# Dividing attention contexts, not probabilities, by the row sums in seven of eight head pairs

## What was changed

In the first seven pairs the probabilities stay unnormalized and are transposed as soon as their exponential is there. After the last unit of such a pair VectorE takes the reciprocals of the pair's row sums, each repeated 64 times, into the upper half of buffer 0 of Pb. In slot 0 of the next pair TensorE transposes these four 128x128 blocks into psPV, and VectorE multiplies the pair's contexts by them. What writes psPV next waits for that multiplication. The last pair is computed as before.

```diff
             def transposes(n, u):
-                pe.wait_ge(norm_done, val(n, UNITS, u + 1))
+                if n < PAIRS - 1:
+                    pe.wait_ge(exp_done, val(n, UNITS, u + 1))
+                else:
+                    pe.wait_ge(norm_done, u + 1)
...
+            def spread_rinv(n):
+                pe.wait_ge(rinv_done, n + 1)
+                pe.wait_ge(ctx_done, val(n + 1, GROUPS, 0))
+                for t in range(OWN):
+                    last = pe.transpose(psPV[:, t * P:(t + 1) * P], Pb[:, 0, HALF + t * P:HALF + (t + 1) * P], identf[:, :])
+                last.then_inc(rinv_spread, 1)
...
# v_transposes, gate_row, late_columns (and context_hi of the first seven pairs):
-                    pe.wait_ge(ctx_done, val(pair, GROUPS, 0))
+                    pe.wait_ge(ctx_scaled, pair)
...
# TensorE, slot j of pair n
                     if j < UNITS:
                         scores(n, j)
+                    if j == 0 and n:
+                        spread_rinv(n - 1)
...
             def exps(n, u):
                 act.wait_ge(max_done, val(n, UNITS, u + 1))
+                if n and u == 0:
+                    act.wait_ge(rinv_done, n)
+                if n and u == 2:
+                    act.wait_ge(rinv_spread, n)
...
+            def invert_all(n):
+                dve.wait_ge(exp_done, val(n, UNITS, UNITS))
+                dve.wait_ge(tp_done, val(n, CHUNKS, CHUNK0[UNITS - 1]))
+                spread = Pb[:, 0, HALF:S].rearrange("p (t h d) -> p h t d", t=OWN, d=D)
+                dve.reciprocal(spread, rowsum[:, :].rearrange("p (h t o) -> p h t o", t=OWN, o=1).broadcast_to([P, 2, OWN, D])
+                               ).then_inc(rinv_done, 1)
+
+            def scale_contexts(n):
+                dve.wait_ge(rinv_spread, n + 1)
+                dve.wait_ge(ctx_done, val(n + 1, GROUPS, 0))
+                dve.tensor_tensor(ctxT[:, :, n, :], ctxT[:, :, n, :], psPV[:, :].rearrange("p (t q) -> p t q", q=P),
+                                  ALU.mult).then_inc(ctx_scaled, 1)
...
# VectorE, slot j of pair n
-                    if 1 <= j < UNITS + 1:
+                    if 1 <= j < UNITS + 1 and n == PAIRS - 1:
                         invert(n, j - 1)
                     if j < UNITS:
                         row_max(n, j)
+                    if j == 0 and n:
+                        scale_contexts(n - 1)
...
-                    if 1 <= j < UNITS + 1:
+                    if 1 <= j < UNITS + 1 and n == PAIRS - 1:
                         normalize(n, j - 1)
                     if 2 <= j < UNITS + 2:
                         pt_lo(n, j - 2)
+                    if j == UNITS + 1 and n < PAIRS - 1:
+                        invert_all(n)
```

More of the change, by code:

```diff
@@ L331, in attention_phase @@
             sem("scores_done"), sem("max_done"), sem("exp_done"), sem("norm_done"), sem("rinv_done"))
+        rinv_spread, ctx_scaled = sem("rinv_spread"), sem("ctx_scaled")
         tp_done, pthi_done, ptlo_done = sem("tp_done"), sem("pthi_done"), sem("ptlo_done")
@@ L690, in late_columns @@
                 pe.wait_ge(late_acc, (COLUMN_PAIR[n] + 1) * KT)
-                pe.wait_ge(ctx_done, val(n, GROUPS, 0))
+                pe.wait_ge(ctx_scaled, n)
                 for t in range(KT):
@@ L869, in context_hi @@
                 act.wait_ge(z_done, z_count(PAIRS - 1, V0 if i in (2, 3) else 1))
-                act.wait_ge(ctx_done, val(PAIRS - 1, GROUPS, 0 if i < OWN else GROUPS - 1 + (i - OWN)))
+                if i < OWN:
+                    act.wait_ge(ctx_scaled, PAIRS - 1)
+                else:
+                    act.wait_ge(ctx_done, val(PAIRS - 1, GROUPS, GROUPS - 1 + (i - OWN)))
                 act.activation(c_hi[:, tiles, pairs, :], ctxT[:, tiles, pairs, :], ACT.Copy).then_inc(chi_done, 1)
@@ L992, in normalize @@
                 width = key_tiles(u) * P
-                dve.wait_ge(rinv_done, val(n, UNITS, u + 1))
+                dve.wait_ge(rinv_done, PAIRS - 1 + u + 1)
                 dve.tensor_scalar(Pb[:, u % 2, 0:width], Pb[:, u % 2, 0:width], rinv[:, u:u + 1], None, ALU.mult
```

## The program it belongs to

```python
scores = jnp.einsum('bhqd,bhkd->bhqk', q, k)
scores = jnp.where(causal, scores, -jnp.inf)
attn = jax.nn.softmax(scores / jnp.sqrt(jnp.float32(D)), axis=-1)
ctx = jnp.einsum('bhqk,bhkd->bhqd', attn, v)
ctx = ctx.transpose(0, 2, 1, 3).reshape(b, s, e)
return ctx @ Wo.T + bo
```

## Where the time went without the edit

| what | value |
|---|---|
| time, median of 3 | 529.77 us (529.61 to 530.33) |
| the profiled execution: its time, its span | 529.25 us, 527.5 us (slowest core) |
| busy over the span: TensorE, VectorE, ScalarE, GpSimd | 91%, 76%, 50%, 20% |
| VectorE `Pb<-Pb,rinv`, 64 times | 61.9 us, 966 ns each |
| TensorE busy in 90 to 140, 140 to 190, 190 to 240 us | 49.46, 47.86, 49.23 us |
| TensorE busy in 240 to 290, 290 to 340, 340 to 390 us | 45.53, 49.25, 48.44 us |
| VectorE busy in the same six stretches | 37.76, 37.32, 38.20, 39.36, 35.02, 40.35 us |
| granted TensorE clock in the same six stretches | 1.00 |

### Its profile

The page is one execution under the profiler, slowest core; times in us unless marked ns, Lnnn a source line. Parts: engine busy times, 40 slices in busy tenths (PEclk is TensorE's granted clock), DMA queues, the critical chain, the costliest instruction groups (busy, mean ns, idle before and its releaser), DMA issues. The chain is left out here.

```text
span 527.5 us, 7301 instructions; the slowest of 8 cores (525.8 to 527.5 us)
## 1 busy us (share of the span) xinstructions
PE 481.1 (91%) x2613; PEld 409.2 (78%) x2613; DVE 399.0 (76%) x778; ACT 265.2 (50%) x490; POOL 107.6 (20%) x60
## 2 busy tenths in 40 slices
PE   0499999999999999999997999999998999999994
PEld 0477787888778878887885888888775877889994
DVE  4898769669848876975789498586988778994853
ACT  1397556647545645664673375454459327333110
POOL 1097303013011110301210111110009800001110
PEclk9999999999999999999999999999998999999998
DMA  8999435224430602433146337113926241001011
GB/s 231 337 335 289 125 79 160 80 81 95 145 81 26 181 33 82 120 120 100 55 128 165 116 83 236 41 40 109 273 98 220 67 115 41 1 1 41 40 42 40
DMA packets 16148, 61.33 MB, mean 116 GB/s; under 512 B 2160, under 2 KB 2544, under 8 KB 15088
## 3 DMA queue, kind: packets, MB, share of 16 engines
q1 hardware_dynamic: 16112, 60.87, 38.2%
HBM read 54.57 MB, written 2.10 MB: 107 GB/s over the span
## 5 line engine op out<-in xcount | busy, mean ns | idle before, releaser
L610 PE MATMUL psX<-hT_hi,W_hi 128*128 128x512 f32 x280 | 113.5, 406 | 0.0
L610 PE MATMUL psX<-hT_lo,W_hi 128*128 128x512 f32 x280 | 110.1, 393 | 0.0
L610 PE MATMUL psX<-hT_hi,W_lo 128*128 128x512 f32 x280 | 109.9, 393 | 0.0
L508 POOL TENSOR_TENSOR W_lo<-W_in,W_hi 128x1024 fp32r<-128x1024 f32 x21 | 50.9, 2427 | 252.0 <-ACT W_hi L893 252.0
L817 ACT ACTIVATE PT_hi<-psT 128x512 fp32r<-128x512 f32 (+1 forms) x96 | 47.2, 527 | 54.4 <-PE psT L578 54.1
L994 DVE TENSOR_SCALAR Pb<-Pb,rinv 128x256 f32<-128x256 f32 (+1 forms) x64 | 61.9, 966 | 0.3
L610 PEld LDWEIGHTS psX<-hT_hi,W_lo 128*128 128x128 f32 x280 | 52.6, 188 | 11.0
L610 PEld LDWEIGHTS psX<-hT_lo,W_hi 128*128 128x128 f32 x280 | 52.8, 189 | 8.9
L610 PEld LDWEIGHTS psX<-hT_hi,W_hi 128*128 128x128 f32 x280 | 52.8, 188 | 8.9
L1002 DVE TENSOR_TENSOR PT_lo<-psT,PT_hi 128x512 fp32r<-128x512 f32 (+1 forms) x96 | 54.3, 592 | 3.5 <-ACT PT_hi L817 3.3
L594 PE MATMUL psPV<-PT_hi,Vs 128*128 128x256 f32 x192 | 47.3, 284 | 5.6 <-DVE PT_lo L1002 3.9
(11 more groups left out here) (260 smaller groups left out, 978.8 us busy)
## 6 DMA issues: line engine op xcount, KB each, us to landing
late_w<-in_wlate SPq DMA_DIRECT2D x32, 512.0 KB, 5.5
W_in<-in_wqkv SPq DMA_DIRECT2D x23, 512.0 KB, 4.7
early_w<-in_wearly SPq DMA_DIRECT2D x16, 512.0 KB, 13.3
Ww_in<-in_w SPq DMA_DIRECT2D x4, 1160.0 KB, 9.9
xn<-in_x SPq DMA_DIRECT2D x8, 512.0 KB, 10.1
Qx<-Qs SPq DMA_DIRECT2D x16, 256.0 KB, 3.8
Wo_in<-in_wo SPq DMA_DIRECT2D x4, 1024.0 KB, 11.6
xt<-in_x SPq DMA_DIRECT2D x4, 512.0 KB, 6.6
```

The lines of the kernel that those rows point to most:

```text
L508: pool.tensor_tensor(out=W[1][:, part, :, :], in0=W_in[:, n % 2, :, :], in1=W[0][:, part, :, :].bitcast(F32), op=ALU.subtract).then_inc(w_ ...
L610: last = pe.matmul(out, weight, moving, start=i == 0, stop=i == ZMM - 1)
```

## On the chip

New time over old: 1.0445, so slower.

| what | before | after |
|---|---|---|
| time | 529.77 us | 554.0 us (554.11 and 553.89) |
| ratio | | 1.0445, 95% interval 1.0404 to 1.0486 |
| profiled execution: time, span | 529.25, 527.5 us | 554.11, 552.3 us |
| VectorE busy | 399.0 us | 392.3 us |
| `Pb<-Pb,rinv` on VectorE | 61.9 us, 64 times | 10.3 us, 8 times |

Two more executions took 596.9 and 596.8 us, with one die at a clock of 0.81 to 0.85; they are left out, as everywhere here.

A forecast was written before the change was run, and what follows sets the result against it. TensorE was taken as the limit in pairs 1 to 6. 529.8 - 7 (waits) + 3.0 (transposes) + 3.2 (stalls) = 529.0 us, with a range of 526.3 to 532.2 us.

The forecast's parts named there:

- one wide reciprocal and one scaling of a 128x512 tile out of PSUM: On VectorE, once per pair: priced at about 0.69 us, like the value subtraction.
- where VectorE has room: Claim that VectorE has room for each pair's wide reciprocal and scaling; the sum gave them no separate term.
- The stalls behind the spread transposes: In pairs 2, 4, 5 and 7, psPV's next writer waits for the scaling: about 0.8 us each, 3.2 us.
- The four transposes: Added TensorE work, right on its path: 0.43 us a pair, seven times 3.0 us.
- The gain: TensorE's waits for VectorE: nearly all of 7.2 us go, plus half a microsecond in pair 0, about 7 us.
- strongest way to slower: Only 3.5 us of waits go, four stalls are 1.4 us each: 534.9 us; slower by over 0.2% had chance 0.32.

## Afterwards

### Why the prediction was wrong

The prediction was 529.0 us, near no change; the kernel took 554.0 us, slower by 4.4%.

**The main cause** is the wide reciprocal. With the reciprocals taken of the eight row sums and then copied out, and nothing else altered, the kernel took 536.3 us: 17.7 of the 24.2 us of loss. With the same edit, and the spread reciprocals in a bank of psB so that psPV's next writer does not wait for the scaling, it took 527.7 us (ratio to the kernel before 0.9951, 0.9932 to 0.9970). The idea of dividing the contexts was sound; the way its reciprocals were made was not.

**The step that failed** is the sentence that each pair gets "one wide reciprocal and one scaling of a 128x512 tile out of PSUM, about 0.69 us like the value subtraction", where VectorE has room. The scaling did take 0.69 us. The reciprocal took 3.34 us, five times as much: a price was carried over from a subtraction of the same size. The trace of the kernel before had two rows of reciprocals that say otherwise:

```profile
L989 DVE RECIPROCAL rinv<-rowsum 128x1 f32<-128x1 f32 x64 | 9.9, 155 | 1.3 <-ACT Pb L805 1.0
L1054 DVE RECIPROCAL c_exp<-c_exp 128x8 f32<-128x8 f32 x1 | 0.2, 203 | 0.0
```

One column took 155 ns and eight took 203 ns, 6.9 ns for each further column; for 512 columns this gives an estimate of 203 + 504 x 6.9 = 3.7 us. The later runs give the slope over a wider stretch: 192 ns for 8 columns, 3343 ns for 512, which is (3343 - 192) / 504 = 6.3 ns a column. A copy of 512 columns took 428 ns. The page "VectorE: DVE Perf Modes" of the Trainium skill (First, the fixed hardware budget) says that Reciprocal is an iterative divide with a repeat count of 8. The trace agrees in kind: a column of it costs nearly five times what a column costs in the scaling, whose 512 columns with their start take 686 ns (6.3 against 1.3 ns each).

**"Where VectorE has room" failed too**, and this multiplied the error. VectorE works its list in order, and the reciprocal stands in slot 9 of a pair's 11, ahead of the last context sum and the last subtraction for the next pair's keys, for which the next pair's first scores wait. Before, VectorE was idle there for 1.47 us. The reciprocal used that up and delayed the key subtraction against the work of the other engines, so that it met a subtraction of GpSimd. Alone a half of it takes 0.69 us; with GpSimd at work one took 2.74 us. This happened at four boundaries. TensorE waited 1.90 us at three of them and 2.73 us at the fourth; at a fifth, without a collision, it waited 2.35 us; together 10.8 us. With GpSimd's subtraction held back until the keys were done, and the wide reciprocal kept, the waits fell to 3.4 us and the kernel took 542.6 us, 11.4 us less. The page "GPSIMD Engine Reference" of the Trainium skill (8. Key points) says that GpSimd shares its SBUF interfaces with VectorE and contends with VectorE instructions that have two SBUF inputs, as this subtraction has; the trace agrees, with 2.74 against 0.69 us.

**The clock was not in the prediction at all.** On the slowest core the granted clock fell to 1.2 GHz behind the waits from pair 1 to 2, 3 to 4, 4 to 5 and 6 to 7, which are the four where the wait for the keys was followed by one for the scaled contexts. From pair 2 to 3, behind a wait of 1.90 us alone, it stayed at 2.4 GHz there. But that is no rule: in the same execution all eight cores had this one wait (1.90 to 1.91 us), and on six of them the clock did fall behind it. The stretches from 200 us of the slowest core and of core 1:

```profile
200.00:205.00 5.00, 3.10 (x17) 2.37 (x16) 4.38 (x6) 0.56 (x2) 2.26 (x1) 1.00 0.30 104
200.00:205.00 5.00, 4.05 (x16) 3.06 (x17) 3.41 (x6) 1.16 (x3) 0.35 (x1) 0.74 0.35 116
```

What decides between the two no run here shows. With dummy products in just these waits the kernel took 546.0 us in place of 554.0 us: the half clock that they removed had cost 8.0 us. The intervals of the two ratios to the kernel before, 1.0251 to 1.0327 and 1.0404 to 1.0486, lie apart. Some half clock was left in that run, so the whole of it cost more. A first attempt with 93 dummy products gave 553.2 us, since 7.1 us of them lay outside the waits. The page "TensorE: Matmul & The Clock Gate" of the Trainium skill (Part 1, What's actually happening) ties the clock to how busy the engine has been; the run agrees, with a mean clock of 0.985 on its slowest core against 0.964.

**The stalls behind the spread transposes** were forecast at 0.8 us, four times 3.2 us. The mechanism was right. Three were 0.87 us; the fourth, from pair 6 to 7, was 2.48 us, since VectorE was then scaling the output weights for 2.36 us ahead of the row maximum. In all they were 5.1 us. With the spread reciprocals put into psB, another bank, so that nothing in psPV waits for the scaling, the kernel was 7.0 us faster beside the wide reciprocal (547.0 us) and 8.6 us faster without it (527.7 against 536.3 us). What this is more than the 5.1 us is likely the clock.

**The four transposes** were forecast at 0.43 us. They start 0.35 us before the next product at full clock, so seven sets are 2.5 us rather than 3.0 us. No run priced them alone.

**The gain** was forecast at 7 us, nearly all waits for the low parts of the probabilities. Of the normalizations 51.6 us went and not some 54 us, since the eight that stayed took 10.3 us. From 60 to 470 us the waits for the low parts were 9.4 us before and 5.4 us after (5.3 us in the fastest variant): some 4 us went. That is near the 3.5 us of the prediction's strongest way to slower, which took the rest for the round trip from the transposes over ScalarE to VectorE. Whether the rest is this round trip, or VectorE's sums for the modulation, was not tried. Those sums grew from 36.8 to 45.6 us; one of them took 2.67 us while GpSimd ran. The likely reason, argued from the timeline only, is that they now meet the GpSimd subtractions that the normalizations used to meet.

Added up: 529.8 + 10.8 (waits for keys) + 5.1 (waits for scaled contexts) + 8.0 (half clock) + 2.5 (transposes) - 4.0 (waits for low parts) = 552.2 us, of 554.0 us measured. The 1.8 us that are left were not traced; the half clock that the dummy products left is not in the sum.

### What to carry to other kernels

Price an operation by a row of the same operation, not of the same size; a reciprocal of repeated values is taken once per value and then copied. An operation on an engine that is not the bottleneck costs nothing only if nothing that the bottleneck awaits is queued behind it, and if the delay does not push its neighbours onto work of another engine with which they contend. Where the bottleneck is TensorE, count a new wait twice: once for itself, and once for the clock that may fall behind it. And before a pattern of one core is taken for a rule, look at the rows of the others.

### What the runs showed of the hardware

- A reciprocal on VectorE took 155 ns for 128x1, 192 to 203 ns for 128x8 and 3343 ns for 128x512; a copy of 128x512, broadcast from eight columns, took 428 ns.
- A float32 subtraction of 64x512 with both inputs in SBUF took 0.69 us alone and 2.74 us beside a GpSimd subtraction of 128x1024, which itself went from 2.39 to 2.63 us.
- 65 dummy products in otherwise idle time of TensorE made the kernel 8.0 us faster; the mean granted clock of the slowest core was 0.985 with them and 0.964 without.
- Behind one and the same wait of 1.90 us of TensorE the granted clock fell on six cores of eight and stayed at 2.4 GHz on two, in one execution.
